# Two token norms: order of the means, image 0 split inside the norms, W1 split in two halves, waits and filler products moved

### Which function is being tuned?

```python
y = layernorm_over_channels(scan(groupnorm(x)), eps=1e-05) * ln_weight + ln_bias
x = x + gelu(y)                                # first norm, round one
t = _to_tokens(x)
t = t + _L1_attn_ref(_ln_t(t), ...)            # first norm, round two, then attention
t = t + _L1_ffn_ref(_ln_t(t), ...)             # second norm, then the experts
...
def _ln_t(v, eps=1e-05):
    m = jnp.mean(v, axis=-1, keepdims=True)
    s = jnp.var(v, axis=-1, keepdims=True)
    return (v - m) / jnp.sqrt(s + eps)
...
def _L1_ffn_ref(x, gate_w, gate_b, w1, b1, w2, b2):
    scores = jnp.einsum('bsd,de->bse', x, gate_w) + gate_b
    probs = jax.nn.softmax(scores, axis=-1)
    # the two largest of four probabilities are kept and normed again
    ...
    h = jax.nn.gelu(jnp.einsum('bsd,edh->ebsh', x, w1) + b1[:, None, None, :], approximate=False)
    y = jnp.einsum('ebsh,ehd->ebsd', h, w2) + b2[:, None, None, :]
    out = jnp.einsum('bse,ebsd->bsd', masked, y)
    return out
```

### Which lines change?

- In both norms the means of both sets of a pair are taken ahead of the first set's variances; ScalarE's order in the first norm's second round follows.
- The norms split image 0 for the stage behind them: high part on ScalarE, low part on GpSimd and DVE ahead of DVE's last scaling. Attention and experts split images 1 to 3 only, the experts on DVE after the gates.
- W1 is loaded and split in two halves: experts 0 and 1 in the second norm, experts 2 and 3 at the start of the expert stage. The two halves are loaded into buffers that the expert stage uses later (`hid`, `work`). Small weights of the expert stage are loaded in the norm.
- Waits: the stores of x2 are waited for by DVE in the second norm, no longer at the end of attention; TensorE's waits for attention's small weights, cleared buffers and ones stand behind its first products.
- `fill`: fewer ahead of and inside the first norm's second round, and four new at the end of each norm.

```diff
-def norm_phase(nc, io, xy, name, x1=None, loads=(), splits=()):
+def norm_phase(nc, io, xy, name, x1=None, qkv_x=None, kept=None, loads=(), splits=(), later=(), ffn=None):
...
+            for dst, src in later:
+                sp.dma_start(dst, src).then_inc(later_loaded, DMA)
+            if ffn is not None:
+                sp.wait_ge(zeros, 2)
+                for i, (c0, n) in enumerate(CT):
+                    sp.dma_start(ffn["gw"][i][:, 0:E], io["gate_w"][c0:c0 + n, :]).then_inc(later_loaded, DMA)
+                sp.wait_ge(later_loaded, (len(later) + 2) * DMA)
             if loads:
                 sp.wait_ge(loaded, len(loads) * DMA)
 
...
             def means(s):
                 if s == 2:
-                    fill(pm, norm_done, 2)
-                    fill(pm, norm_done, 3, 2)
-                    fill(pm, norm_done, 4, 2)
-                    fill(pm, gelu_done, 2)
-                    for n in range(1, CS):
-                        fill(pm, added, n)
+                    for signal, count in ((norm_done, 2), (norm_done, 3), (norm_done, 4), (added, 1), (added, 2), (added, 3)):
+                        fill(pm, signal, count)
                 if s >= SETS:
                     pe.wait_ge(added, (s - SETS + 1) * CS)
...
             def variances(s):
                 if s >= SETS:
                     pe.wait_ge(rstd_done, s)
-                    fill(pv, cen_done, s * IMG + 1)
                     fill(pv, sq_done, s * IMG + 1)
...
             for s in range(0, rounds * SETS, 2):
                 means(s)
                 widen_means(s)
-                if s == 0:
-                    means(s + 1)
-                    widen_means(s + 1)
-                    variances(s)
-                else:
-                    variances(s)
-                    means(s + 1)
-                    widen_means(s + 1)
+                means(s + 1)
+                widen_means(s + 1)
+                variances(s)
                 widen_rstds(s)
                 variances(s + 1)
                 widen_rstds(s + 1)
+            fill(pm, norm_done, rounds * B - 2, 2)
+            fill(pm, norm_done, rounds * B - 1, 2)
 
         @block.scalar
         def _(act):
@@ -947,19 +949,30 @@
             else:
                 invert(0)
                 squares(1)
+            if ffn is not None:
+                split(0)
+                split(1)
+                act.wait_ge(norm_done, 1)
+                for i, (_, n) in enumerate(CT):
+                    nc.scalar.activation(ffn["xh"][i][0:n, 0:L].bitcast(F32R), image(i, 0), ACT.Copy).then_inc(x_high, 1)
             invert(1)
             if x1 is not None:
                 gelu(0)
                 gelu(1)
...
-            for n in range(len(splits)):
+            for n in range(0 if ffn is None else 2, len(splits)):
                 split(n)
             if x1 is not None:
                 copy_mean(2)
-                squares(2)
+                squares(2, [0])
+                copy_mean(3)
+                squares(2, [1])
+                squares(3, [0])
                 invert(2)
-                copy_mean(3)
-                squares(3)
+                squares(3, [1])
+                act.wait_ge(norm_done, B + 1)
+                nc.scalar.activation(qkv_x[0][:].bitcast(F32R), image(0, 0), ACT.Copy).then_inc(qkv_high, 1)
+                nc.scalar.activation(qkv_x[2][0:CT[1][1], :].bitcast(F32R), image(1, 0), ACT.Copy).then_inc(qkv_high, 1)
                 invert(3)
...
         @block.gpsimd
@@ -967,11 +980,20 @@
             for n, (src, high, low) in enumerate(splits):
                 pool.wait_ge(split_high, n + 1)
                 nc.gpsimd.tensor_tensor(low.bitcast(F32R), src, high, ALU.subtract)
+                if ffn is not None and n == 1:
+                    pool.wait_ge(x_high, 1)
+                    nc.gpsimd.tensor_tensor(ffn["xl"][:, 0:L].bitcast(F32R), image(0, 0), ffn["xh"][0][:, 0:L], ALU.subtract)
+            if x1 is not None:
+                pool.wait_ge(qkv_high, 1)
+                nc.gpsimd.tensor_tensor(qkv_x[1][:].bitcast(F32R), image(0, 0), qkv_x[0][:], ALU.subtract)
...
         @block.vector
         def _(dve):
             nc.vector.memset(mean_w[:], 1.0 / C).then_inc(ready, 1)
             nc.vector.memset(eps[:], 1e-5).then_inc(ready, 1)
+            if ffn is not None:
+                for i in range(2):
+                    nc.vector.memset(ffn["gw"][i][:], 0.0).then_inc(zeros, 1)
...
+            if kept is not None:
+                dve.wait_ge(*kept)
             centre(0)
             centre(1)
             scale(0)
+            if ffn is not None:
+                n = CT[1][1]
+                dve.wait_ge(x_high, 2)
+                nc.vector.tensor_tensor(ffn["xh"][1][n:2 * n, 0:L].bitcast(F32R), image(1, 0), ffn["xh"][1][0:n, 0:L], ALU.subtract)
             scale(1)
             if x1 is not None:
                 residual()
                 centre(2)
                 centre(3)
                 scale(2)
+                n = CT[1][1]
+                dve.wait_ge(qkv_high, 2)
+                nc.vector.tensor_tensor(qkv_x[2][n:2 * n, :].bitcast(F32R), image(1, 0), qkv_x[2][0:n, :], ALU.subtract)
                 scale(3)
...
-        xh, xl, xb = (sb(n, [128, L]) for n in ("xnh", "xnl", "xnb"))
+        xh, xl, xb = qkv_x
...
-            sp.wait_ge(x2_stored, B * 2 * DMA)
...
         @block.tensor
         def _(pe):
-            pe.wait_ge(w_in, 4 * DMA)
-            pe.wait_ge(set_done, 3)
-            pe.wait_ge(ones_done, 1)
...
-                    pe.wait_ge(xl_done, b + 1)
-                    pe.wait_ge(xb_done, b + 1)
+                    if b:
+                        pe.wait_ge(xl_done, b)
+                        pe.wait_ge(xb_done, b)
...
                 job(b, kind)
+            pe.wait_ge(w_in, 4 * DMA)
+            pe.wait_ge(set_done, 3)
+            pe.wait_ge(ones_done, 1)
             score(0)
             score(1)
...
 
-            tokens(0)
...
         def _(pool):
             def tokens(b):
 
-                pool.wait_ge(xh_done, b * 2 + 1)
+                pool.wait_ge(xh_done, b * 2 - 1)
                 nc.gpsimd.tensor_tensor(xl[:].bitcast(F32R), xy[0][:, bcols(b)], xh[:], ALU.subtract).then_inc(xl_done, 1)
 
-            tokens(0)
             for i in range(2):
                 last = nc.gpsimd.memset(vx[i][:, :, :, HD:], 1.0)
             last.then_inc(ones_done, 1)
...
-                dve.wait_ge(xh_done, (b + 1) * 2)
+                dve.wait_ge(xh_done, b * 2)
                 nc.vector.tensor_tensor(xb[n:2 * n, :].bitcast(F32R), xy[1][:, bcols(b)], xb[0:n, :], ALU.subtract).then_inc(xb_done, 1)
 
-            tokens(0)
             for i in range(2):
                 nc.vector.memset(kvd[i][:], 0.0).then_inc(set_done, 1)
             nc.vector.memset(qf[1][CT[1][1]:, :], 0.0).then_inc(set_done, 1)
...
+READY = 2
...
+            "hid": sb("hid", [128, 3, L]), "work": sb("work", [128, 3 * L]),
+            "gw": [sb(f"gw{i}", [n, 32]) for i, (_, n) in enumerate(CT)],
+            "gb": sb("gb", [128, E]), "ident": sb("ident", [128, 128]), "b1": sb("b1", [128, E, HT]),
+            "b2": [sb(f"b2_{i}", [128, E]) for i in range(2)]}
...
+        hid = [ffn["hid"][:, i, :] for i in range(3)]
+        work = ffn["work"]
+        w1_rest = work[:].rearrange("p (i e h) -> p i e h", i=2, e=E - READY)
...
-        term = [sb("termA", [128, L]), sb("termB", [128, HALF])]
-        acc = [sb("accA", [128, L]), sb("accB", [128, HALF])]
+        term = [work[:, 0:L], work[:, L:L + HALF]]
+        acc = [work[:, L + HALF:2 * L + HALF], work[:, 2 * L + HALF:]]
...
         @block.sync
         def _(sp):
-            sp.wait_ge(zeros, 2)
-            for i, (c0, n) in enumerate(CT):
-                sp.dma_start(gw[i][:, 0:E], io["gate_w"][c0:c0 + n, :]).then_inc(gw_in, DMA)
-            sp.dma_start(gb[:], io["gate_b"].to_broadcast([128, E])).then_inc(gw_in, DMA)
-            sp.dma_start(ident[:], io["c_ident"]).then_inc(gw_in, DMA)
-            sp.dma_start(b1[:], io["b1"]).then_inc(w_in, DMA)
-            sp.dma_start(b2[0][:], io["b2"][0:128, :]).then_inc(w_in, DMA)
-            for v in halves(b2[1]):
-                sp.dma_start(v, io["b2"][128:C, :]).then_inc(w_in, DMA)
             sp.sem_inc(stored, ONE)
...
-                pe.wait_ge(gw_in, 4 * DMA)
...
             def hidden(b, n):
                 e, t = divmod(n, HT)
                 if n:
                     pe.wait_ge(gelu_done, b * NE + n)
+                if isinstance(b, int) and t == 0 and e >= READY:
+                    pe.wait_ge(w1_low, 2 * (e - READY + 1))
                 for half in range(2):
                     for i, (w, x) in enumerate(PARTS):
...
-                    pe.wait_ge(x_low, b + 1)
-                    pe.wait_ge(xB_low, b + 1)
+                    pe.wait_ge(x_low, b)
+                    pe.wait_ge(xB_low, b)
                 for n in range(NE):
-                    if first and n == 0:
```

(109 more changed lines are left out.)

19 lines of the change are left out of this document (9 added, 10 removed).

### Where does the old version spend its time?

The page is one execution under the profiler, slowest core; times in us unless marked ns, Lnnn a source line. Parts: engine busy times, 40 slices in busy tenths (PEclk is TensorE's granted clock), DMA queues, the critical chain, the costliest instruction groups (busy, mean ns, idle before and its releaser), DMA issues. The chain is left out here.

```text
span 2548.2 us, 26915 instructions
## 1 busy us (share of the span) xinstructions
PE 2256.8 (89%) x9564; PEld 991.4 (39%) x9564; DVE 1682.3 (66%) x1275; ACT 1058.7 (42%) x1190; POOL 1288.3 (51%) x546
## 2 busy tenths in 40 slices
PE   7988899977899778998776779999995999999998
PEld 3433243322433223332222145454441555555554
DVE  4699999999999999999999535544554310011111
ACT  3455454544554445554443544454443311111121
POOL 0699999899998999989997000000002100000000
PEclk9998999999999999999999789999996999999999
DMA  3221111221111122111120432422323101010100
GB/s 82 48 51 42 34 42 35 46 61 43 42 35 43 34 66 51 34 42 34 42 56 11 113 87 49 103 50 75 72 53 103 52 13 50 25 49 25 49 25 12
DMA packets 43314, 126.06 MB, mean 49 GB/s; under 512 B 11240, under 2 KB 12200, under 8 KB 42792
## 3 DMA queue, kind: packets, MB, share of 16 engines
q1 hardware_dynamic: 43176, 124.32, 19.8%
HBM read 32.99 MB, written 9.50 MB: 17 GB/s over the span
## 5 line engine op out<-in xcount | busy, mean ns | idle before, releaser
L704 POOL TENSOR_TENSOR hc<-hst,bc 128x1024 f32<-128x1024 f32 x384 | 907.6, 2383 | 108.8 <-DVE hst L641 104.4
L641 DVE TENSOR_TENSOR_SCAN hst<-pda,dbu 128x1024 f32<-128x1024 f32 x384 | 874.5, 2277 | 8.2 <-DVE dbu L632 7.8
L495 ACT ACTIVATE pda<-pda,a_neg 128x1024 f32<-128x1024 f32 x384 | 416.2, 1086 | 432.9 <-PE pda L328 429.8
L632 DVE TENSOR_TENSOR dbu<-pdtu,bc 128x1024 f32<-128x1024 f32 x384 | 460.9, 1200 | 51.1 <-PE pdtu L315 50.9
L328 PE MATMUL pda<-pdt,sel 128*128 128x512 f32 x768 | 289.7, 459 | 112.7 <-DVE hst L641 111.6
L315 PE MATMUL pdtu<-pdu,sel 128*128 128x512 f32 x768 | 311.1, 487 | 61.6 <-DVE dbu L632 59.4
L356 PE MATMUL py<-hc,ssum 128*32 128x256 f32 x3072 | 345.7, 522 | 17.5 <-POOL hc L704 17.0
L1829 DVE SCALAR_TENSOR_TENSOR termA<-pA,b,gA 128x1024 f32<-128x1024 f32 x16 | 20.6, 1285 | 462.7 <-PE pB L1690 452.8
L1736 ACT ACTIVATE hid<-ph,b 128x1024 f32<-128x1024 f32 x96 | 107.0, 1115 | 441.8 <-PE ph L1674 441.8
L328 PEld LDWEIGHTS pda<-pdt,sel 128*128 128x128 f32 x768 | 119.0, 195 | 368.6 <-DVE hst L641 270.8
L302 PE MATMUL pz<-xy,wbc 128*128 (+1 forms) x480 | 223.2, 552 | 6.3 <-issue 1.7
(11 more groups left out here) (238 smaller groups left out, 2449.2 us busy)
## 6 DMA issues: line engine op xcount, KB each, us to landing
pdt<-tH SPq DMA_DIRECT2D x48, 256.0 KB, 3.6
pdt<-tL SPq DMA_DIRECT2D x48, 256.0 KB, 4.3
pdu<-spW SPq DMA_DIRECT2D x48, 256.0 KB, 3.8
pdu<-spL SPq DMA_DIRECT2D x48, 256.0 KB, 4.4
stack<-hi SPq DMA_DIRECT2D x64, 128.0 KB, 2.4
stack<-lo SPq DMA_DIRECT2D x64, 128.0 KB, 2.4
gA<-gates_scratch SPq DMA_DIRECT2D x16, 512.0 KB, 4.3
udup<-xy SPq DMA_DIRECT2D x24, 256.0 KB, 4.6
```

Source lines behind the costliest of these rows:

```text
L495: nc.scalar.activation(pda[u % 2][:], pda[u % 2][:], ACT.Exp, scale=a_neg[:, g:g + 1]).then_inc(decay_done, 1)
L632: nc.vector.tensor_tensor(dbu[u % 3][:], pdtu[:], bc[:, k, 0, :], ALU.mult).then_inc(dbu_done, 1)
L641: nc.vector.tensor_tensor_scan(o(hst[u % NH_ST]), o(pda[u % 2]), o(dbu[u % 3]), 0.0, ALU.mult, ALU.add).then_inc(scan_done, 1)
L704: nc.gpsimd.tensor_tensor(hc[u % N_HC][:], hst[u % NH_ST][:], bc[:, k, 1, :], ALU.mult).then_inc(hc_done, 1)
```

### How long did it take before?

| | |
|---|---|
| median of 3 runs | 2548.36 us (2544.83 to 2550.98) |
| the profiled execution: its time, its span | 2549.98 us, 2548.2 us |
| busy share PE, PEld, DVE, ACT, POOL | 89%, 39%, 66%, 42%, 51% |
| mean granted clock of PE | 0.962 |
| first norm, about | 1405 to 1475.7 us |
| second norm, about | 1928.5 to 1972.4 us |

### What was predicted before the run?

The prediction took the kernel as bound by short steps handed from engine to engine and work that must end before a stage may, not by TensorE or DMA. Terms summed 12 + 19 = 31 us, giving 2517 us, range 2507 to 2529.

### What happened to the run time?

The kernel now needs 1.1% less time.

The kernel after the change took 2518.19 us (median of 4 runs, 2514.65 to 2526.83), the kernel before 2548.88 us (median of 4, 2544.83 to 2550.98): a ratio of 0.9893 with a 95% interval of 0.9871 to 0.9915. That is 30.7 us faster, by the interval 21.7 to 32.9 us.

What follows compares the result with a forecast made beforehand.

Steps and rivals of the forecast that it cites:

- first norm's second round (order 4, fewer idle products 2): First norm: both means ahead nearly close DVE's 8.74 us wait, counted as 4 us; fewer products of no use give 2.
- attention's start: Attention's first products: image 0 split in the norm and waits moved behind the first jobs save 6 us.
- stores of x2 overlapped with the second norm: Second norm's start: its mean starts 5.29 us late behind attention's last store; overlapping that gives 3.5 us.
- second norm's end no longer behind GpSimd's split of W1: Second norm's end: splitting two experts of W1, and starting earlier because first loads are smaller, gives 9 us.
- entry of the expert stage: Expert stage's start: image 0 done ahead and the others later, so gate scores are copied sooner; 5 us.
- products at half clock given back: Second norm's start, granted clock 0.56: less idle time gives back some 2 us of TensorE's products at half clock.
- The slower kernel that the prediction named as a rival: Norms and following starts: clock stays at half, GpSimd's splits slow DVE's, barriers come later; 2556 us, slower given 0.02.

Runs made afterwards that it cites:

- six variants: The six follow-up kernels: the change's second half alone, and five times the kernel after with one part dropped, put back or moved; 2518.57 to 2532.70 us.

### Why was the prediction right, and where its steps were off?

The prediction was 2517 us (2507 to 2529); 2518.2 was measured. Its steps, as forecast and as the two profiles have them (the steps add up to 31.5 us; the prediction wrote 31):

```
                                                          forecast  profiles
first norm's second round (order 4, fewer idle products 2)   6        3.4
attention's start                                            6        2.8
stores of x2 overlapped with the second norm                 3.5      2.0
second norm's end no longer behind GpSimd's split of W1      9        9.2
entry of the expert stage                                    5        4.9
products at half clock given back                            2        2.95
sum                                                         31.5     25.25
```

**The main cause.** Most of the gain, 14 of 25.25 us, comes from serial work taken off two places, the second norm's end and the start of the expert stage. Before, DVE's last scaling ended at 1963.1 us, but the stage ended only when GpSimd had split all of W1, and the first hidden product came 10.66 us behind the scaling; now it comes 1.49 us behind it. With W1 split whole in the norm again, and the rest as after, that gap went back to 6.61 us, and the stretch from attention's end to the first product of the experts' second layer grew by 6.3 us. And before, DVE split four images for 12.54 us ahead of the copy of the gate scores, so that the first product of the second layer came 17.22 us behind the first hidden one; now 12.37, and 17.08 with the old order at that place put back alone. The change from the end of attention on, without the new first norm and attention, kept 21.2 of the 25.25 us in the profiles and took 2529.5 us, 19 less than the kernel before. The forecast sized these two steps rightly: it read each from the row that ended last in its stage.

Of the first of them one reason was wrong. The forecast let GpSimd start its splits earlier because the first loads are smaller. It did start earlier, 24.0 us behind the norm's first cleared buffer instead of 30.5, but the loads weren't what it had waited for: before, the last of the four (issued at 1931.7 us, 20.8 us to landing) was there 3.8 us ahead of ScalarE's first high part of W1 (1956.25 us), and after, the first half was there at 1934.3 us, 10 us ahead of it (1944.76). What moved is ScalarE's order: expert 0's high parts now come ahead of the norm's last reciprocal root. The 4.05 us of this step that W1 whole in the norm didn't bring back fit that and a second thing: before, the first hidden product also waited 1.43 us behind GpSimd's end, for ScalarE's high part of image 0. Neither was put back alone.

**Attention's start, forecast 6 us, measured 2.8.** The first part of this step held: the products start 0.47 us behind the norm instead of 6.60. The failed part was that nothing behind them would wait. DVE frees the banks of the first products, and DVE itself waited 4.4 us for the load of alpha, which the old start had hidden. TensorE stood for 3.95 us. With that wait moved behind the first jobs, attention was 5.4 us shorter (440.3 us behind the norm, not 445.7).

This agrees with the Trainium skill, DMA: Bandwidth & Descriptors, Rules for kernel authors, which says to issue a transfer early and to wait for it late: alpha was issued as late as ever, and once TensorE came earlier its wait lay in front.

**The first norm, forecast 6 us, measured 3.4 us between the two profiles, and not certain.** DVE's wait for the second mean fell from 8.74 to 2.49 us. Two parts of the change took some of it back: the low part of image 0 took 2.33 us of DVE, and TensorE's clock was 0.71 from 1445 us to the norm's end, against 0.82 before. A third thing lies between the two profiles, but it isn't the change. With fewer products of no use TensorE took the second round's first sum 3.8 us sooner after the norm's start, yet DVE's centring began only 0.95 us sooner, because DVE was still busy with the residual sums: eight of them took 11.58 us instead of 9.16, the last two 2.42 each instead of 1.21, while GpSimd split weights. They took 11.6 us in all six variants too, also in the one with the first norm of before; only in the profile before DVE kept its 1.21 us, and GpSimd's splits took 5.00 us instead of 3.78. The same instructions took 67.1 to 70.2 us in five profiles, and the norm of before 69.2 and 70.5 in two, so 3.4 us lies at the upper end of what the runs allow. With the second set's mean taken behind the first set's variances again, and the fewer products and the split kept, the norm took 78.85 us, at half clock for most of the round: the order is needed once those products are fewer.

**The stores, forecast 3.5 us, measured 2.0 between the two profiles.** At the end of attention the wait for the last store was to overlap with the second norm. The gap between attention's last sum and the second norm's first cleared buffer fell from 4.35 to 1.69 us, and to the same 1.69 in all six variants. The norm itself, up to the last scaling, took 35.2 us in the profile after against 34.6 before, because it waited 2.28 us for its spread matrix, whose load is issued only when the stage begins (5.7 us from issue to landing, 4.5 before). That wait isn't a fixed price of the change: with the same loads in the queues the matrix landed 3.4 to 3.7 us behind its issue in three of the six variants, whose norm didn't wait for it, and the norm took 32.3 to 34.5 us there. Why it lands late in some executions stays open.

**The clock, forecast 2 us, measured 2.95, but at another place.** The forecast took its 2 us from the second norm's start, where the granted clock was 0.56. There the first sums took 3.21 us instead of 3.79, 0.6 us less, and the mean clock of that norm was 0.61 against 0.60. The 2.95 us lie behind the first product of the experts' second layer: its first two groups took 3.78 and 1.98 us before, 1.98 and 1.08 after. That the size fits is luck. The products of no use at the norms' ends aren't what did it: without them the first group took the same 1.98 us, and the 1.0 us that the stretch ahead of it lost stood against 1.2 us won at the barrier. With the expert stage's start as before it took 1.98 us too. Why only the kernel before ran these products at half clock stays open; only one profile shows it.

What TensorE did ahead of a change of its clock agrees with the Trainium skill, TensorE: Matmul & The Clock Gate, Part 1, by which "the default state is throttled, and activity releases the throttle": in the profile after it had stood for 2.65 us ahead of the last sums of the second norm, and the granted clock was 0.50 from 1944 to 1950 us; it was 1.00 from 1958.35 to 1970.76, where TensorE worked 11.70 of 12.41 us.

**The slower kernel that the prediction named as a rival didn't come, though parts of it are there.** It had the clock at half through both norms and the starts behind them, and GpSimd's splits slowing DVE's work, for 2556 us. DVE's low part of image 0 took 2.33 and 2.09 us in the norms, beside GpSimd's work, and 1.16 us an image behind them. But the clock was 0.80 in the first norm and 0.61 in the second, about as before (0.80 and 0.60), and 1.00 at the experts' start. With the old order of the sums and the fewer products of no use, the first norm's second round did run near half clock (0.53).

**That the time came out so near is in part chance.** The steps sum to 25.25 us in the profiles, 30.7 us were timed. The timed interval (21.7 to 32.9 us) holds both. The profiled execution of the kernel after was the slowest of its four (2526.8 us, the median 2518.2), that of before 1.1 us above its median. The rest can lie in the scan, which differs by up to 12 us between profiles of the same instructions, or in the second norm, which differs by 2.9 us; no run here settles it.

### What carries over to other kernels?

- At the end of a stage, look for the engine that ends last and for what it still does. A split or load that only later work needs can be cut, and a part of it moved behind the next stage's start: here a half of W1 moved off the stage's end gave 5.1 us there, while its 7.2 us on GpSimd cost nothing behind the first products.
- When a stage starts earlier, list what all its engines wait for in the first microseconds, also those that only free buffers. A load that a late start had hidden comes to the front: 4.4 us of wait for alpha here, and attention 5.4 us shorter with that wait moved back.
- When work starts earlier than before, look at which wait really held it: here ScalarE's order, and not the size of the loads.
- Products of no use are worth measuring by stretch: at the second norm's end four of them cost as much as they gave back.

### What did the runs show of the hardware?

- DVE's subtraction on 64x1024 float32 from SBUF took 1.16 us alone (3.49 us for three) and 3.1 us while GpSimd subtracted too (12.50 us for four); GpSimd's took 2.4 us alone and 3.1 us then. DVE's scaling with an operand from PSUM took 4.61 us for four whether GpSimd worked or not. By the Trainium skill, SBUF — State Buffer, Terms, the two engines hold a shared pair of ports one at a time, for a whole instruction. The direction agrees, the size doesn't: the pair took 3.1 us, less than the 3.5 us that both take alone one after the other, and the measurement decides.
- Either of the two can be the one that waits. Beside GpSimd's two splits of attention's weights, two of DVE's eight residual sums took 2.42 us instead of 1.21 in seven profiles; in the eighth, of the kernel before, none did, and GpSimd's two took 5.00 us instead of 3.78.
- The scan, with 5504 products in each of the eight profiles, took 1396.6 to 1408.9 us, and TensorE's mean granted clock in it was 0.96 to 0.98 (0.98 at 1398.7 and at 1403.1 us, so the clock alone doesn't order them). An effect under about 5 us is read in the stretch that it touches, and not in a median of four.
